# Eight buffers for the first weight, row shifts on GpSimd, and another order of the first steps

## The edit

LAG goes from 8 to 6. The 32 blocks of w1 get eight buffers, four of them the old ones, two in the later part of tile 1's GELU output and two in the ring for x (`w1slot`); w2 keeps four, and its first loads wait for other blocks of w1. GpSimd now makes the shift as well as the scale, with two more small operations and a drain for a group of 128 rows, so `shift` leaves VectorE; ScalarE instead of VectorE turns the identity to bf16. On VectorE all four statistics of tile 1 now stand between the first `red` calls; the first group of alphas is split in two; tile 1's rows are normalized and turned at earlier steps, and two more signs are taken ahead.

```diff
-LAG = 8
+LAG = 6
...
-TR_AT = {5: (0,), 6: (1,), 8: (2, 3)}
-
-ALPHA_G = ((0, 4), (4, 6), (6, 8), (8, 10), (10, 12), (12, 16), (16, 20), (20, 24), (24, 28), (28, 32))
-ALPHA_AT = {1: 0, 5: 1, 7: 2, 8: 3, 9: 4, 11: 5, 14: 6, 17: 7, 19: 8, 22: 9}
+TR_AT = {3: (0,), 4: (1,), 5: (2,), 6: (3,)}
+
+ALPHA_G = ((0, 2), (2, 4), (4, 6), (6, 8), (8, 10), (10, 12), (12, 16), (16, 20), (20, 24), (24, 28), (28, 32))
+ALPHA_AT = {1: 0, 2: 1, 5: 2, 7: 3, 8: 4, 9: 5, 11: 6, 14: 7, 17: 8, 19: 9, 22: 10}
...
         return i + 4
     if i < 32:
-        return max(LAG + 3, LAG + 2 + (8 * (i - LAG)) // 5)
+        return LAG + 4 + (8 * (i - LAG)) // 5
     return signs_by(31) + (3 * (i - 31)) // 5
...
+    w1x = over(g1, "w1x", [128, 2 * D], F32, 24576)
...
+
+    def w1slot(i):
+
+        e = i % 8
+        if e < 4:
+            return wslot(e)
+        if e < 6:
+            return w1x[:, D * (e - 4): D * (e - 3)]
+        return xbr[:, D * (e - 6): D * (e - 5)]
...
         def xb_load(t, j):
             if 4 * t + j >= 10:
                 sy.wait_ge(act_xnb, 4 * t + j - 1)
+            else:
+                sy.wait_ge(act_sgn, 32)
+                sy.wait_ge(dve_red, 32)
             sy.dma_start(out=xbr[:, D * (j % 2): D * (j % 2 + 1)],
...
         def w_load(i):
-            if i >= 4:
-                sy.wait_ge(act_sgn, i - 3)
-                sy.wait_ge(dve_red, i - 3)
-            src = w1_h[i, :, :] if i < 32 else w2_h[i - 32, :, :]
-            sy.dma_start(out=wslot(i), in_=src).then_inc(ld_w[i % 4], 16)
+            if i < 32:
+                if i >= 8:
+                    sy.wait_ge(act_sgn, i - 7)
+                    sy.wait_ge(dve_red, i - 7)
+                sy.dma_start(out=w1slot(i), in_=w1_h[i, :, :]).then_inc(ld_w1[i % 8], 16)
+            else:
+
+                n = i - 7 if i < 36 else i - 3
+                sy.wait_ge(act_sgn, n)
+                sy.wait_ge(dve_red, n)
+                sy.dma_start(out=wslot(i), in_=w2_h[i - 32, :, :]).then_inc(ld_w[i % 4], 16)
...
             g.tensor_tensor(ve[:, c: c + 1], mv[:, 2 * c + 1: 2 * c + 2], konst[:, 0:1], ALU.add)
+            g.tensor_tensor(ve[:, 4 + c: 5 + c], mv[:, 2 * c: 2 * c + 1], konst[:, 4:5], ALU.mult)
             g.drain()
-            g.tensor_tensor(stt[:, rc(gg): rc(gg) + 1], ve[:, c: c + 1], konst[:, 1:2], ALU.pow).then_inc(pool_rs, 1)
+            g.tensor_tensor(stt[:, rc(gg): rc(gg) + 1], ve[:, c: c + 1], konst[:, 1:2], ALU.pow)
+            g.drain()
+            g.tensor_tensor(stt[:, nmc(gg): nmc(gg) + 1], ve[:, 4 + c: 5 + c], stt[:, rc(gg): rc(gg) + 1],
+                            ALU.mult).then_inc(pool_rs, 1)
...
-        def shift(g):
-            c = g % 4
+        def accum(g):
             v.wait_ge(pool_rs, g + 1)
-            v.scalar_tensor_tensor(stt[:, nmc(g): nmc(g) + 1], mv[:, 2 * c: 2 * c + 1], -1.0,
-                                   stt[:, rc(g): rc(g) + 1], ALU.mult, ALU.mult).then_inc(dve_nmr, 1)
-
...
         def accum_to(last):
             for g in range(done["acc"], last + 1):
-                shift(g)
                 accum(g)
             done["acc"] = last + 1
...
         def red(i):
-            v.wait_ge(ld_w[i % 4], 16 * (i // 4 + 1))
+            v.wait_ge(ld_w1[i % 8], 16 * (i // 8 + 1))
             if i >= 8:
                 v.wait_ge(pe_al, group_of(i - 8) + 1)
             v.tensor_reduce(wab[:, 128 * (i % 8): 128 * (i % 8 + 1)],
-                            wslot(i).rearrange("p (h c) -> p h c", c=8),
+                            w1slot(i).rearrange("p (h c) -> p h c", c=8),
                             axis=AX.X, op=ALU.add, apply_absolute_value=True).then_inc(dve_red, 1)
...
-        v.wait_ge(ld_eye, 16)
-        v.tensor_copy(eyeb[:], eyef[:]).then_inc(dve_eye, 1)
-
-        stats(0)
-        for g in range(1, 4):
+
+        for g in range(4):
             stats(g)
-            shift(g - 1)
-        shift(3)
         copy_tr(0, 0)
         copy_tr(0, 1)
         copy_tr(0, 3)
-        for i in range(4):
-            red(i)
+        red(0)
+        red(1)
         stats(4)
+        stats(5)
         alpha(0)
-        stats(5)
-        shift(4)
+        red(2)
+        red(3)
+        stats(6)
+        stats(7)
+        alpha(1)
         red(4)
-        stats(6)
-        shift(5)
         red(5)
-        alpha(1)
         copy_tr(1, 0)
-        stats(7)
-        shift(6)
         red(6)
-        shift(7)
+        alpha(2)
         red(7)
-        alpha(2)
         copy_tr(1, 2)
         red(8)
         red(9)
...
-        for q in range(5, 10):
+        for q in range(6, 11):
             for i in range(*ALPHA_G[q]):
                 red(i)
-            if q > 5:
-                alpha(q - 1)
-            if q < 8:
-                accum(2 * q - 8)
-                accum(2 * q - 7)
+            alpha(q - 1)
+            if q < 9:
+                accum(2 * q - 10)
+                accum(2 * q - 9)
         done["acc"] = 8
-        alpha(9)
+        alpha(10)
         v.drain()
...
         def sgn(i):
-            s.wait_ge(ld_w[i % 4], 16 * (i // 4 + 1))
+            if i < 32:
+                s.wait_ge(ld_w1[i % 8], 16 * (i // 8 + 1))
+            else:
+                s.wait_ge(ld_w[i % 4], 16 * ((i - 32) // 4 + 1))
             dst = s1T[:, D * i: D * (i + 1)] if i < 32 else s2T[:, D * (i - 32): D * (i - 31)]
-            src = wslot(i)
+            src = w1slot(i) if i < 32 else wslot(i)
             if i == 40:
                 s.wait_ge(dve_acc, 8)
...
+            if t == 1 and m == 24:
+                s.wait_ge(dve_red, 32)
...
-            s.wait_ge(dve_nmr, n + 1)
+            s.wait_ge(pool_rs, n + 1)
...
         s.wait_ge(dve_init, 1)
         s.activation(ms[:, 0:1], konst[:, 0:1], AF.Square)
+        s.wait_ge(ld_eye, 16)
+        s.activation(eyeb[:], eyef[:], AF.Identity).then_inc(act_eye, 1)
         rows(0, 0)
         sgn(0)
         for j in range(1, 4):
@@ -1144,19 +1162,17 @@
         copy_tr(0, 2)
         for i in range(1, 4):
             sgn(i)
+        rows(1, 0)
         for i in range(32 + LAG):
             for w in range(signs_by(i - 1) if i else 4, signs_by(i)):
                 sgn(w)
             if i < 32:
                 gelu(0, i)
-            if i < 2:
-                rows(1, i)
-            if i == 3:
-                rows(1, 2)
-                rows(1, 3)
-            if i in (5, 7):
-                copy_tr(1, i - 4)
-            if i == 9:
+            if i < 3:
+                rows(1, i + 1)
+            if i in (3, 5):
+                copy_tr(1, i - 2)
+            if i == 7:
                 head(0)
             if i >= LAG:
                 gelu(1, i - LAG)
```

More of the change, by code:

```diff
@@ L158, in build_program @@
     b1c = sb("b1c_s", [128, 32], F32)
-    konst = sb("konst", [128, 4], F32)
+    konst = sb("konst", [128, 5], F32)
     st6 = sb("st6", [128, 2 * 12], F32)
     mv = sb("mv", [128, 4 * 2], F32)
-    ve = sb("ve", [128, 4], F32)
+    ve = sb("ve", [128, 8], F32)
     ms = sb("ms", [128, 4], F32)
@@ L217, in build_program @@
     ld_w = [sem(f"ld_w{i}") for i in range(4)]
+    ld_w1 = [sem(f"ld_w1_{i}") for i in range(8)]
     ld_q = [sem(f"ld_q{i}") for i in range(5)]
@@ L227, in build_program @@
     st_d = [sem(f"st_d{i}") for i in range(3)]
-    pe_tr = sem("pe_tr"); dve_tr = sem("dve_tr"); act_tr = sem("act_tr"); dve_eye = sem("dve_eye")
+    pe_tr = sem("pe_tr"); dve_tr = sem("dve_tr"); act_tr = sem("act_tr"); act_eye = sem("act_eye")
     pe_h1 = sem("pe_h1"); pe_o2 = sem("pe_o2"); pe_al = sem("pe_al"); pe_a2 = sem("pe_a2")
@@ L236, in build_program @@
     dve_init = sem("dve_init"); dve_red = sem("dve_red"); dve_al = sem("dve_al"); dve_mv = sem("dve_mv")
-    dve_nmr = sem("dve_nmr"); dve_acc = sem("dve_acc"); dve_ev = sem("dve_ev")
+    dve_acc = sem("dve_acc"); dve_ev = sem("dve_ev")
     dve_y = sem("dve_y"); dve_pre = sem("dve_pre"); dve_z = sem("dve_z"); dve_hs = sem("dve_hs")
@@ L656, in tensor_prog @@
         t_.wait_ge(dve_init, 2)
-        t_.wait_ge(dve_eye, 1)
+        t_.wait_ge(act_eye, 1)
         for j in range(4):
@@ L733, in stats @@
             v.bn_aggr(mv[:, 2 * c: 2 * c + 2], s).then_inc(dve_mv, 1)
-        def shift(g):
-            c = g % 4
+        def accum(g):
             v.wait_ge(pool_rs, g + 1)
-            v.scalar_tensor_tensor(stt[:, nmc(g): nmc(g) + 1], mv[:, 2 * c: 2 * c + 1], -1.0,
-                                   stt[:, rc(g): rc(g) + 1], ALU.mult, ALU.mult).then_inc(dve_nmr, 1)
-        def accum(g):
             if g % 32 == 0:
@@ L781, in w2abs @@
             i = 32 + 2 * kp
-            v.wait_ge(ld_w[i % 4], 16 * (i // 4 + 1))
-            v.wait_ge(ld_w[i % 4 + 1], 16 * (i // 4 + 1))
+            v.wait_ge(ld_w[i % 4], 16 * ((i - 32) // 4 + 1))
+            v.wait_ge(ld_w[i % 4 + 1], 16 * ((i - 32) // 4 + 1))
             if kp == 0:
@@ L926, in vector_prog @@
         v.memset(konst[:, 2:3], RMS_EPS)
+        v.memset(konst[:, 4:5], -1.0)
         v.drain()
@@ L1121, in xn @@
```

(2 more changed lines are left out.)

## The computation

```python
def _binarize(w):
    alpha = mean(abs(w), axis=1, keepdims=True)
    return alpha * sign(w)

xn = layernorm(x)                                   # x: 65536 rows of 1024
h  = gelu(xn @ _binarize(w1).T + b1)                # w1: 4096 x 1024
ffn = h @ _binarize(w2).T + b2                      # w2: 1024 x 4096
xh = (xn[:, :64] @ G) @ omega_out_w.T + omega_out_b # G, code: from mean of xn over the sequence
attn = rmsnorm(xn + omega_mix * xh + vq_mix * code) * norm_w
out = x + attn + ffn
```

## The kernel as it stood

| what | before |
|---|---|
| time, median of 3 runs | 1898.89 us (1894.76 to 2021.72) |
| profiled execution, its own time | 1893.7 us |
| span of its slowest core (core 6) | 1892.1 us (other cores from 1882.8) |
| busy: TensorE matmul, VectorE, ScalarE, GpSimd | 97%, 45%, 36%, 11% of the span |
| TensorE busy in the first 200 us | 163.8 us |
| TensorE busy from 200 to 1890 us | 1674.4 of 1690 us |

### One profiled run, no edit

One profiled execution on the slowest core, in us unless ns is written; L12 is line 12 of the kernel. 1 busy time (PEld: TensorE's weight loads), 2 busy tenths in 40 slices (PEclk: granted clock), 3 DMA queues, 4 the chain that ended last, 5 costly groups with the idle time before them and its releaser, 6 DMA issues.

```text
span 1892.1 us, 24413 instructions; the slowest of 8 cores (1882.8 to 1892.1 us)
## 1 busy us (share of the span) xinstructions
PE 1838.2 (97%) x8432; PEld 899.8 (48%) x8528; DVE 842.6 (45%) x1136; ACT 685.5 (36%) x856; POOL 207.1 (11%) x355
## 2 busy tenths in 40 slices
PE   4899999999999999999999999999999999999998
PEld 2454445444454544545445454454544445454453
DVE  6556457364545555466323224435434353223232
ACT  5576114223052332505215053351534525143240
POOL 2000024100212212000000000101001010000000
PEclk9899999999999999999999999999999999999999
DMA  7466455576415335075320413615244250402101
GB/s 220 149 192 218 150 151 172 146 217 157 156 45 145 134 90 189 22 205 180 68 89 1 134 56 69 176 40 139 68 113 133 56 145 12 127 30 68 66 1 45
DMA packets 114769, 216.34 MB, mean 114 GB/s; under 512 B 65733, under 2 KB 65830, under 8 KB 114650
## 3 DMA queue, kind: packets, MB, share of 16 engines
q1 hardware_dynamic: 102554, 171.55, 31.0%
q0 software_dynamic: 12096, 43.22, 7.7%
HBM read 158.12 MB, written 41.94 MB: 106 GB/s over the span
## 4 chain that ended last, share of the span: by engine, by line
PE 89%; DMA 4%; DVE 2%; issue 2%; ACT 1%; DVEq 1%; SPq 0%; POOL 0%; ACTq 0%; POOLq 0%
PE K L585 43%; PE K L569 42%; DMA wreg<-w2t 2%; DMA wreg<-w1t 2%; DVE wreg L790 1%; PE K L600 1%; PE K L601 1%; ACT s1T L1065 0%; PE K L696 0%; DVE wab L763 0%; PE K L673 0%; ACT g L1074 0%; PE K L550 0%; PE K L652 0%; DVE preb L831 0%
## 5 line engine op out<-in xcount | busy, mean ns | idle before, releaser
L585 PE MATMUL K<-s2T,g 128*128 128x512 fp8e4 x3904 | 852.2, 380 | 1.0 <-DVE tmp L806 0.9
L569 PE MATMUL K<-xn_a,s1T 128*128 128x512 bf16 x3752 | 838.5, 380 | 12.8 <-ACT g L1074 6.7
L1074 ACT ACTIVATE g<-K,b1c_s,alpha 128x512 bf16<-128x512 f32 x512 | 395.3, 774 | 656.8 <-PE K L569 639.3
L569 PEld LDWEIGHTS K<-xn_a,s1T 128*128 128x128 fp8e4 x3840 | 434.8, 113 | 406.6 <-issue 15.0
L585 PEld LDWEIGHTS K<-s2T,g 128*128 128x128 bf16 x3904 | 381.6, 98 | 464.4 <-issue 8.8
L806 DVE SCALAR_TENSOR_TENSOR tmp<-K,alpha 128x512 f32<-128x512 f32 x96 | 66.2, 690 | 307.6 <-PE K L585 307.6
L820 DVE TENSOR_TENSOR preb<-preb,K 128x512 f32<-128x512 f32 x64 | 43.8, 685 | 302.8 <-PE K L601 302.8
L831 DVE SCALAR_TENSOR_TENSOR preb<-preb,rstd,gamma_rep 128x1024 f32<-128x1024 f32 x64 | 82.0, 1281 | 167.7 <-POOL rstd L446 167.7
L1092 ACT ACTIVATE xnb<-xbr,stt 128x1024 bf16<-128x1024 f32 x56 | 67.9, 1235 | 128.5 <-DMA xbr<-x 76.6
L1125 ACT ACTIVATE preb<-zbuf,stt 128x1024 f32<-128x1024 f32 x48 | 59.3, 1235 | 124.5 <-DMA zbuf<-x 122.9
L1135 ACT ACTIVATE junk<-preb 128x1024 bf16<-128x1024 f32 x64 | 67.7, 1058 | 60.8 <-DVE preb L821 56.4
(11 more groups left out here) (151 smaller groups left out, 716.2 us busy)
## 6 DMA issues: line engine op xcount, KB each, us to landing
pring<-x SPq DMA_DIRECT2D x75, 512.0 KB, 3.8
xbr<-x SPq DMA_DIRECT2D x56, 512.0 KB, 4.8
out<-zbuf POOLq DMA_DIRECT2D x55, 512.0 KB, 3.0
wreg<-opwz SPq DMA_DIRECT2D x64, 384.0 KB, 4.8
zbuf<-x SPq DMA_DIRECT2D x48, 512.0 KB, 3.6
wreg<-w1t SPq DMA_DIRECT2D x32, 512.0 KB, 4.6
wreg<-w2t SPq DMA_DIRECT2D x32, 512.0 KB, 4.6
out<-pring POOLq DMA_DIRECT2D x16, 512.0 KB, 5.6
```

What stands on the lines that cost most here:

```text
L569: mm = t_.matmul(bank[:, :], s1v[:, m, :, c], src[:, 512 * c: 512 * (c + 1)], start=(c == 0), stop=(c == 7))
L585: mm = t_.matmul(bank[:, :], gsrc[:, 512 * k + 128 * j: 512 * k + 128 * (j + 1)], s2T[:, D * k + 512 * hf: D * k + 512 * (hf + 1)], start= ...
L1074: s.activation(g_of(t)[:, 512 * m: 512 * (m + 1)], KB[q % 3][:, :], AF.Gelu, bias=b1c[:, m: m + 1], scale=alpha1[:, m: m + 1]).then_inc(ac ...
```

## Forecast, written ahead of the run

TensorE was taken to bound the kernel, with gains possible only while weights come in. Idle time (9 and 2 us) and clock (4 us) made 15 us, less 2 given back: 13 us off 1898.9, about 1886 us, range 1872 to 1899.

## Timing with the edit

Run time went down by 0.86%.

The changed kernel takes 1879.56 us (median) against 1896.83 us before; the ratio is 0.9914, with a 95% interval of 0.9886 to 0.9942, about 16 us less. The profiled execution took 1879.2 us, the span of its slowest core (core 7) is 1877.7 us.

A forecast was written before the change was run, and what follows sets the result against it.

The forecast's parts named there:

- The ceiling of 28 us: From 20 to 120 us: the most the change can win, 19.9 us of idle TensorE plus 5.2 and 3.6 us of clock.
- 9 us of the idle time between 40 and 80 us: TensorE's idle time from 40 to 80 us: 9 us won by loads running ahead and tile 1's blocks filling holes.
- Tile 1's blocks start earlier and fill the holes: Tile 1's blocks start some steps earlier, filling TensorE's waits for alphas and keeping the clock up; no size of its own.
- 2 us after 80 us: TensorE's idle time after the 40 to 80 us stretch: 2 us won.
- 4 us of the clock: TensorE's granted clock while the weights come in: 4 us won of the 5.2 and 3.6 us lost.
- 2 us given back: Tile 0's second product, already waiting 2.7 us for signs of w2, cannot outrun w2's loads: 2 us taken off.
- Little changes ahead of 20 us: Before 20 us: little gain, since ScalarE takes the first sign, behind w1's first block, before going on with the rows.
- The way to the other side: GpSimd's longer chain delays tile 1's rows, w2's loads end no earlier, clock drops twice as long: adds 9 us, 1908 us.

## Looking back

### Why the prediction was right

The prediction was 1886 us, with 13 us saved; 1879.56 us and about 16 us were measured.

**The main cause.** In the kernel before, blocks of w1 were asked for too late: VectorE waited 26.0 us for them (24.1 to 28.3 us on the eight cores), because the load queue waited 73.6 us for ScalarE to take the signs that free the four buffers, and ScalarE took them behind GELUs that themselves waited 16.4 us for alphas from those blocks. With the eight buffers alone the old kernel took 0.9924 of its time; with two signs taken earlier and nothing else, 0.9928; the whole change with the ring back at four, 0.9916; the whole change, 0.9914. Each repair alone is worth 14 us or so, and both together not measurably more. They don't add because either one leaves TensorE little to win in that stretch: from 60 to 100 us it was busy for 32.8 us before, 39.9 us with the eight buffers alone, 38.6 us with the two signs alone and 40.0 us with the whole change.

One thing stays open. The change with neither repair (four buffers, and no signs further ahead than LAG 6 brings) kept the gain as well: 0.9923, with 17.0 us of VectorE's wait for w1 left and TensorE busy for 36.0 of those 40 us on the slowest core (36.0 to 38.9 on the eight). LAG 6 also moves the signs earlier, so this fits the same circle, but no run parts it from the earlier rows of tile 1.

**The ceiling of 28 us** that the prediction put on the gain (19.9 us idle and 8.8 us of clock from 20 to 120 us) was the right frame. It left out what the profiled core lost behind it, 2.7 us of TensorE and a clock of 0.91 between 200 and 220 us.

**"9 us of the idle time between 40 and 80 us."** Before, 4.8 and 6.6 us were idle there; after, 3.2 and none: 8.2 us. Right. The cause given, that the ring of four holds the loads back and eight buffers let them run ahead, was half of it: the buffers suffice (0.9924 when nothing else is changed) but aren't needed, since the changed kernel with four buffers keeps the gain (1878.05 us). The prediction had read VectorE's wait for the DMA and not gone on to what the load had waited for.

**"Tile 1's blocks start earlier and fill the holes."** Tile 1's first block starts at 45.95 us instead of 54.10 us. But tile 0's seventh block now starts at 44.23 us instead of 38.25 us, since tile 1's rows and turns go first; from 20 to 40 us nothing is won (5.2 us idle, 5.1 before). The new order has a price of its own: TensorE waits 3.0 and 1.9 us for VectorE to copy tile 1's turned rows, which stand behind blocks of w1 in VectorE's order. These 5.0 us are the largest part of the 12.6 us that the changed kernel still waits between 20 and 220 us, and no run moved them. With tile 1's rows left where they were, the eight buffers alone and the two earlier signs alone reach the sums for the last alphas at the same 107 us, so the earlier start of tile 1 isn't needed once either repair is in. What it does without them is the open point above.

**"2 us after 80 us", "4 us of the clock", and 2 us given back** because the second product waits for w2. Here the sizes were off. From 80 to 140 us nothing was won: 3.6 us were idle before and 4.1 us after. By the granted clock of 20 us stretches the kernel before lost 10.6 us to the clock (0.74 once, 0.91 three times, the last between 200 and 220 us) and the changed one 3.6 us (0.91 twice): 7 us by that estimate. TensorE's busy time gives less: up to the start of tile 0's last two units, the same work took it 176.7 us before and 171.6 us after, 5 us and not 4. The 2.7 us that the second product had waited for w2 went altogether instead of growing; they were a poor guide, since the other seven cores had waited 0 to 1.0 us there. What is given back lies elsewhere: tile 1's first product stops for 1.7 and 2.4 us, because the last alphas' sums stand at step 22 of TensorE's order, VectorE waits 11.0 us for them (from 97.0 to 108.0 us) and frees no buffer of w2 till then. With those sums two steps earlier the kernel took 1874.78 us. So w2's stage is the next limit: the five kernels that have either repair of w1 and these sums at step 22 reach the sums at 106.84 to 107.69 us and start the last two units of tile 0 at 199.18 to 200.37 us; with the sums earlier it is 194.90 us.

**"Little changes ahead of 20 us."** Right: VectorE starts on the rows 3.7 us earlier (5.46 instead of 9.21 us), since it no longer waits for the identity, but TensorE's first block starts no earlier (at 21.49 us, after 21.03 us before). ScalarE takes the first sign at 14.65 us, when the first block of w1 has landed, and the second row group stands behind it.

**The way to the other side**, that GpSimd's longer chain delays tile 1's rows and adds 9 us, did not come: with the shifts back on VectorE the kernel takes 1878.50 us, the same, and TensorE waits as long for tile 1's copied rows (5.1 us).

### What to carry to other kernels

When an engine waits for a load, ask next what the load waited for: the queue's own waits named the signs (73.6 us), and one number in the order of ScalarE was worth as much as four more buffers. The Trainium skill, Perfetto Trace Analysis, section Optimization Strategy, says that consistent bubbles can mean too few buffers; here the bubbles went with more buffers (0.9924) and equally with the same buffers freed earlier (0.9928). Two repairs of one wait don't add: after the first, look for the new limit (here the last alphas, worth another 3 to 5 us) before building the second.

### What the runs showed of the hardware

A wait costs TensorE more than its length, but not always. In the changed kernel a wait of 2.43 us ended at 129.43 us, and the next two blocks took 2.52 and 2.98 us instead of 1.89; in the kernel before a wait of 2.56 us at 68 us left the blocks behind it at 1.89 us. With four buffers and the signs no further ahead than LAG 6 brings, a wait of 3.78 us was followed by a block of 3.58 us, at a granted clock of 0.50, which is the lower of the two levels (1.2 and 2.4 GHz). First the two blocks of the changed kernel, then the kernel before:

```profile
129.43 2.52 PE L593 MATMUL K<-xn_b,s1T 128*128 128x512 bf16 x8 [2.43 <-ACT g L1090]
131.75 2.98 PE L593 MATMUL K<-xn_a,s1T 128*128 128x512 bf16 x8
```

```profile
44.34 3.58 PE L569 MATMUL K<-xn_a,s1T 128*128 128x512 bf16 x8 [4.42 <-ACT g L1074]
...
68.06 1.02 PE L673 MATMUL K<-ones,wab 128*128 128x1 f32 x8 [2.56 <-DVE wab L763]
...
70.67 1.89 PE L569 MATMUL K<-xn_a,s1T 128*128 128x512 bf16 x8
```

The Trainium skill, TensorE: Matmul & The Clock Gate, section HAM oscillation — how this bites in real kernels, describes an array that falls back to half its rate during a wait for a load and starts its next work at that rate. The trace agrees in kind: in the kernel before, a wait of 4.42 us ended at 44.34 us, the next block took 3.58 us, and the granted clock from 40 to 60 us was 0.74 (0.83 to 0.91 on the other seven cores); in the changed kernel no wait of that stretch was longer than 1.93 us, and the clock was 1.00 (0.91 on two of the others). The length of a wait alone doesn't tell the price: with only the two signs taken earlier, the same wait of 4.42 us was followed by a block of 3.14 us.
